# Two tiles normalised by ScalarE, and the keys of chunk 0 in halves of 256 tokens

### Which function is being tuned?

```python
x = x + attn(layernorm(x))      # linear attention with a feature map
x = x + ffn(layernorm(x))       # relu(u @ W1 + b1) @ W2 + b2

def attn(u):                    # 16 heads of 64
    q, k, v = split(u @ w_qkv.T)
    fm = lambda t: exp(t @ rf.T / 8 - norm(t))
    kv = einsum('bhnf,bhnd->bhfd', fm(k), v)
    den = einsum('bhnf,bhf->bhn', fm(q), fm(k).sum(2))
    return (einsum('bhnf,bhfd->bhnd', fm(q), kv) / (den + 1e-6)) @ w_out.T + b_out
```

### What was edited?

Tiles 0 and 1 are normalised by ScalarE, as `rstd * x + (-mean * rstd)`; VectorE writes the negated mean. The keys of chunk 0 are made in two halves of 256 tokens into the two halves of one PSUM bank, and are still copied out 512 wide. The key stage starts after two tiles, with the first halves of groups 0 and 1 around the transposes of tiles 2 and 3, and tile 6 is now transposed in chunk 0. x tiles 4 and 5 wait for key weight piece 3, tiles 6 and 7 for piece 5, tiles 8 to 15 for piece 7. Some `stats`, `norm`, `ln` and `ut` calls change places to suit.

```diff
             for g in range(4):
                 xload(g)
+            s.wait_ge(m_wk[3], 16)
             for g in range(4, 6):
                 xload(g)
-            s.wait_ge(m_wk[2], 16)
+            s.wait_ge(m_wk[5], 16)
             for g in range(6, 8):
                 xload(g)
-            s.wait_ge(m_wk[6], 16)
+            s.wait_ge(m_wk[7], 16)
             for g in range(8, 16):
                 xload(g)
...
             def kgroup(c, j, half=0):
                 b = j % 2
-                lo, w = (half * 256, 256) if c == 1 else (0, 512)
-                take(b)
-                if c == 0:
+                lo, w = (half * 256, 256) if c < 2 else (0, 512)
+                if c != 0 or half == 0:
+                    take(b)
+                if c == 0 and half == 0:
                     t.wait_ge(m_wk[j], 16)
-                if j == 0 and c == 1:
-                    t.wait_ge(a_ut, 6 + 2 * half)
-                elif j == 0:
-                    t.wait_ge(a_ut, 4 * c + 4)
+                if j == 0:
+                    t.wait_ge(a_ut, 4 * c + 2 + 2 * half if c < 2 else 4 * c + 4)
+                o = lo if c == 0 else 0
...
             def kstage(c):
+                if c == 0:
+                    kgroup(0, 0, 0)
+                    tr(2)
+                    kgroup(0, 1, 0)
+                    tr(3)
+                    busy(4)
+                    for j in range(8):
+                        if j >= 2:
+                            kgroup(0, j, 0)
+                        kgroup(0, j, 1)
+                        if j in (4, 6, 7):
+                            tr(4 + (4, 6, 7).index(j))
+                    return
                 if c == 1:
                     for j in range(8):
                         kgroup(1, j, 0)
                         if j in (2, 5):
-                            tr(6 + j // 5)
+                            tr(7 + j // 5)
                     nkprod(0, 4)
                     for j in range(8):
                         kgroup(1, j, 1)
-                        if j in (1, 2, 4, 5):
-                            tr(8 + (1, 2, 4, 5).index(j))
+                        if j in (1, 3, 5):
+                            tr(9 + j // 2)
                     return
...
-            for n in range(4):
-                tr(n)
-                busy((8, 8, 5, 5)[n])
+            tr(0)
+            busy(8)
+            tr(1)
+            busy(5)
             t.wait_ge(d_init, N_INIT)
...
+            def norm(n):
+                s.wait_ge(d_nm, n + 1)
+                s.wait_ge(a_rs, n + 1)
+                s.activation(out=nmr[:, n:n + 1], in_=nmean[:, n:n + 1], func=AF.Identity,
+                             scale=rstd[:, n:n + 1]).then_inc(a_nr, 1)
+                s.wait_ge(a_nr, n + 1)
+                s.activation(out=ub[n][:], in_=xt(n), func=AF.Identity, bias=nmr[:, n:n + 1],
+                             scale=rstd[:, n:n + 1]).then_inc(a_un, 1)
...
             ln(0)
+            norm(0)
             ln(1)
+            norm(1)
             ut(0)
             ln(2)
             ut(1)
...
             stats(0)
+            nmean_(0)
             v.wait_ge(m_id, 16)
             v.tensor_copy(ident[:], bias[:, 0:128]).then_inc(d_id, 1)
             stats(1)
-            norm(0)
+            nmean_(1)
             stats(2)
-            norm(1)
             stats(3)
             norm(2)
             norm(3)
```

More of the change, by code:

```diff
@@ L68, in build_nc @@
         rstd = sbuf("rstd", [128, 32], F32)
+        nmean = sbuf("nmean", [128, 2], F32)
+        nmr = sbuf("nmr", [128, 2], F32)
         nkl = sbuf("nkl", [128, 64], F32)
@@ L161, in build_nc @@
         d_wz = sem("dve_warm")
+        d_nm, a_nr, a_un = sem("dve_nmean"), sem("act_nmr"), sem("act_u")
         d_init, d_bn, d_mv, d_u, d_sk, d_kpre, d_ss, d_kz, d_kvb, d_sc, d_sq, d_rD, d_qs, d_m, d_x, d_o = [
@@ L200, in sp_prog @@
                     s.wait_ge(p_q, c * 8 + 8)
-                s.wait_ge(d_u, 16 + g + 1)
+                s.wait_ge(d_u, 14 + g + 1)
                 s.dma_start(out=uT[:, c * 4096:(c + 1) * 4096].rearrange("p (d t) -> p d t", d=8)
@@ L277, in tr @@
                 take(b)
-                t.wait_ge(d_u, n + 1)
+                if n < 2:
+                    t.wait_ge(a_un, n + 1)
+                else:
+                    t.wait_ge(d_u, n - 1)
                 for dc in range(8):
@@ L291, in kgroup @@
                 b = j % 2
-                lo, w = (half * 256, 256) if c == 1 else (0, 512)
-                take(b)
-                if c == 0:
+                lo, w = (half * 256, 256) if c < 2 else (0, 512)
+                if c != 0 or half == 0:
+                    take(b)
+                if c == 0 and half == 0:
                     t.wait_ge(m_wk[j], 16)
-                if j == 0 and c == 1:
-                    t.wait_ge(a_ut, 6 + 2 * half)
-                elif j == 0:
-                    t.wait_ge(a_ut, 4 * c + 4)
+                if j == 0:
+                    t.wait_ge(a_ut, 4 * c + 2 + 2 * half if c < 2 else 4 * c + 4)
+                o = lo if c == 0 else 0
                 for dc in range(8):
                     at = c * 4096 + dc * 512 + lo
-                    ins = t.matmul(bank(b)[:, 0:w], wkb[:, (j * 8 + dc) * 128:(j * 8 + dc + 1) * 128],
+                    ins = t.matmul(bank(b)[:, o:o + w], wkb[:, (j * 8 + dc) * 128:(j * 8 + dc + 1) * 128],
                                    uT[:, at:at + w], start=dc == 0, stop=dc == 7)
+                if c == 0 and half == 0:
+                    return
                 ins.then_inc(p_k, 1)
@@ L377, in kstage @@
                     kgroup(c, j)
-                    if c >= 2 and j == 1:
+                    if j == 1:
                         nkprod(c - 1, 4)
-                    if c == 0 and j in (3, 5):
-                        tr(4 + j // 5)
-                    elif c == 2 and j % 2 == 0:
+                    if c == 2 and j % 2 == 0:
                         tr(12 + j // 2)
@@ L614, in kstage @@
                         kcopy(0, j)
[L615 to L618, removed]
+                        if j in (3, 4, 6):
+                            ln(4 + (3, 4, 6).index(j))
+                        if j in (4, 6, 7):
+                            ut(4 + (4, 6, 7).index(j))
+                    ln(7)
                 elif c == 1:
@@ L621, in kstage @@
                         kcopy(1, j, 0)
-                        if j in (0, 4):
-                            ln(7 + j // 4)
                         if j in (2, 5):
-                            ut(6 + j // 5)
+                            ut(7 + j // 5)
+                        if j in (3, 6):
+                            ln(8 + j // 6)
                     nkrows(0)
-                    ln(9)
                     for j in range(8):
                         kcopy(1, j, 1)
[L630 to L633, removed]
+                        if j in (0, 2):
+                            ln(10 + j // 2)
+                        if j in (1, 3, 5):
+                            ut(9 + j // 2)
+                    ln(12)
                 else:
@@ L815, in kstage @@
                     sqk(0, 0)
+                    sqk(0, 1)
                     norm(4)
                     stats(5)
-                    sqk(0, 1)
+                    sqk(0, 2)
                     norm(5)
-                    sqk(0, 2)
                     stats(6)
                     sqk(0, 3)
+                    sqk(0, 4)
                     norm(6)
-                    sqk(0, 4)
                     stats(7)
                     sqk(0, 5)
+                    sqk(0, 6)
                     norm(7)
-                    sqk(0, 6)
                     sqk(0, 7)
@@ L832, in kstage @@
                     sqk(1, 0)
+                    sqk(1, 1)
                     norm(8)
-                    sqk(1, 1)
                     stats(9)
                     sqk(1, 2)
+                    sqk(1, 3)
                     norm(9)
-                    sqk(1, 3)
                     stats(10)
@@ L850, in kstage @@
                     sqk(1, 5, 1)
-                    norm(12)
                     sqk(1, 6, 1)
                     sqk(1, 7, 1)
+                    norm(12)
                 else:
@@ L980, in dve_prog, with nmean_ @@
             v.memset(ssb[:], 0.0).then_inc(d_init, 1)
+            def nmean_(n):
+                v.wait_ge(d_mv, n + 1)
+                v.tensor_scalar(out=nmean[:, n:n + 1], in0=mv[:, 2 * n:2 * n + 1], scalar1=-1.0, scalar2=1.0,
+                                op0=OP.mult, op1=OP.mult).then_inc(d_nm, 1)
             stats(0)
+            nmean_(0)
             v.wait_ge(m_id, 16)
```

### What did one profiled run look like?

One profiled execution on the slowest core, in us unless ns is written; L12 is line 12 of the kernel. 1 busy time (PEld: TensorE's weight loads), 2 busy tenths in 40 slices (PEclk: granted clock), 3 DMA queues, 4 the chain that ended last, 5 costly groups with the idle time before them and its releaser, 6 DMA issues.

```text
span 741.6 us, 10572 instructions; the slowest of 8 cores (739.9 to 741.6 us)
## 1 busy us (share of the span) xinstructions
PE 730.4 (98%) x3976; PEld 347.5 (47%) x3976; DVE 281.5 (38%) x402; ACT 208.9 (28%) x335; POOL 18.8 (3%) x38
## 2 busy tenths in 40 slices
PE   8989999999999999999999999999999999999998
PEld 3475555554444444444444444444444444444443
DVE  5386155564585866353013913013013013013013
ACT  3466344457444433210310310310310310310310
POOL 3010000000000000000000000000000000000000
PEclk9999999999999999999999999999999999999999
DMA  8993301726020337029433600042700000013014
GB/s 206 218 253 58 58 2 27 119 56 114 1 41 17 58 49 123 1 57 143 84 58 57 114 0 1 1 68 46 114 1 1 0 1 1 0 57 156 15 57 171
DMA packets 27168, 48.29 MB, mean 65 GB/s; under 512 B 18544, under 2 KB 18672, under 8 KB 24304
## 3 DMA queue, kind: packets, MB, share of 16 engines
q0 software_dynamic: 4896, 25.51, 21.2%
q1 hardware_dynamic: 22080, 22.04, 10.1%
q10 hardware_dynamic: 144, 0.07, 0.1%
HBM read 60.54 MB, written 8.39 MB: 93 GB/s over the span
## 4 chain that ended last, share of the span: by engine, by line
PE 95%; DVE 2%; issue 1%; DMA 1%; ACT 1%; DVEq 0%; ACTq 0%
PE P L523 30%; PE P L543 30%; PE P L464 8%; PE P L328 7%; PE P L476 7%; PE P L302 6%; PE P L342 1%; PE P L353 1%; PE P L438 1%; DMA xr<-x 1%; PE P L399 1%; DVE bnst L782 1%; PE T L280 1%; PE P L288 1%; DVE ub L796 0%
## 5 line engine op out<-in xcount | busy, mean ns | idle before, releaser
L974 DVE TENSOR_TENSOR xr<-xr,P 128x1024 f32<-128x1024 f32 x63 | 76.9, 1221 | 312.2 <-PE P L543 312.2
L523 PE MATMUL P<-uT,w_a 128*128 128x512 bf16 x512 | 112.3, 379 | 0.0
L523 PE MATMUL P<-uT,wo_bf 128*128 128x512 bf16 x512 | 111.2, 379 | 0.0
L730 ACT ACTIVATE h_odd<-P,b_sb 128x1024 bf16<-128x1024 f32 x32 | 35.7, 1115 | 182.4 <-PE P L523 182.4
L730 ACT ACTIVATE wq_bf<-P,b_sb 128x1024 bf16<-128x1024 f32 x32 | 35.6, 1114 | 158.2 <-PE P L523 158.2
L523 PEld LDWEIGHTS P<-uT,wo_bf 128*128 128x128 bf16 x512 | 50.0, 98 | 60.5
L523 PEld LDWEIGHTS P<-uT,w_a 128*128 128x128 bf16 x512 | 50.0, 98 | 60.4
L476 PE MATMUL P<-uT,wq_bf 128*128 128x512 bf16 x256 | 60.0, 379 | 0.0
L302 PE MATMUL P<-uT,wk_bf 128*128 128x512 bf16 (+1 forms) x320 | 58.3, 336 | 0.9 <-ACT k L601 0.7
L464 PE MATMUL P<-wo_bf,qp 128*128 128x512 bf16 x256 | 57.4, 379 | 0.4 <-issue 0.3
L328 PE MATMUL P<-wv_bf,uT 128*128 128x512 bf16 x256 | 57.8, 379 | 0.0
(11 more groups left out here) (85 smaller groups left out, 520.0 us busy)
## 6 DMA issues: line engine op xcount, KB each, us to landing
xr<-x SPq DMA_DIRECT2D x16, 512.0 KB, 9.6
w_a<-w POOLq DMA_DIRECT2D x8, 1024.0 KB, 13.2
out<-xr SPq DMA_DIRECT2D x15, 512.0 KB, 2.6
wo_bf<-w POOLq DMA_DIRECT2D x4, 1024.0 KB, 13.5
w_c<-w POOLq DMA_DIRECT2D x4, 1024.0 KB, 16.5
wk_bf<-wk POOLq DMA_DIRECT2D x8, 256.0 KB, 13.1
wv_bf<-wv POOLq DMA_DIRECT2D x2, 1024.0 KB, 14.4
wq_bf<-wq POOLq DMA_DIRECT2D x2, 1024.0 KB, 9.2
```

The source lines that it names most:

```text
L523: ins = t.matmul(bank(lo + r), w[:, (ic % 4) * 1024 + dc * 128:(ic % 4) * 1024 + (dc + 1) * 128], uT[:, ch * 4096 + dc * 512:ch * 4096 + ( ...
L730: s.activation(out=h[blk % 2][:, ic * 1024:(ic + 1) * 1024], in_=PP[(ic + 1) % 2][:], func=AF.Relu, bias=b1s[:, i:i + 1]).then_inc(a_h, 1)
L974: v.tensor_add(xt(g), xt(g), PP[lo // 2][:]).then_inc(d_o, 1)
```

### How long did it take before?

| what | value |
|---|---|
| median of 3 runs | 743.22 us (743.21 to 743.53) |
| the profiled execution, its own time | 743.45 us |
| its span, slowest core | 741.6 us (739.9 to 741.6 over the cores) |
| TensorE matmul busy | 730.4 us, 98% of the span |
| VectorE busy | 281.5 us, 38% |
| ScalarE busy | 208.9 us, 28% |
| granted TensorE clock | 9 or more tenths in every slice |
| x tiles, 512 KB each, median from issue to landing | 9.6 us |
| key weight pieces, 256 KB each, the same | 13.1 us |

### What was expected?

The prediction took TensorE, busy 98% of the span, as the bound; 1.5 us from earlier first keys plus about 0.8 from VectorE running ahead made 2.3 us saved, so 740.9 us, range 739.2 to 743.8.

### Did it help?

New time over old: 1.0065, so slower.

The changed kernel takes 748.12 us (median of 4 runs, 747.69 to 749.02) against 743.34 us before (4 runs): slower, ratio 1.0065, 95% interval 1.0049 to 1.0081. The profiled execution took 749.02 us, with spans of 743.3 to 747.1 us over the cores; the median core is at 744.4 us.

The account below looks back on a forecast made before the run.

Parts of the forecast that it names:

- first keys sooner, less two transposes and four fillers behind them: Start of chunk 0's keys: first keys 3.4 us sooner, less 1.9 us of transposes and fillers put behind, leaves 1.5 us.
- VectorE ahead, last gap closed: Before tile 11's transpose: VectorE's statistics and normalisation run 1 to 2 us ahead, closing part of the last gap, about 0.8 us.
- counter-case: Transfers: piece 3 lands near 24, tile 4 is transposed near 36.6, 4 us absorbed, 748 us; chance of slower 0.12.
- That ScalarE would have tile 1 by 13.5 to 14 us: Start of kernel: ScalarE normalises tile 1 near 13.5 to 14 us, no later than VectorE did at 14.3.
- the first keys would come near 16.7: Chunk 0: first keys need only tiles 0 and 1 and start at about 16.7 us, 3.4 us sooner.
- the condition that only holding tiles 4 and 5 back brings the first key pieces in time: Key weight transfers: piece 0 lands near 17.7 us at present; only holding back tiles 4 and 5 brings it earlier.
- the one on the transfers: Stated doubt: held-back tiles 4 and 5, then 6 and 7, land 6.0 to 14.7 us after their later issue.

### Why was the prediction wrong?

The forecast was 740.9 us, and the changed kernel took 748.12 against 743.34 before. The main cause: x tile 4 comes too late. Put behind key weight piece 3, it is issued at 19.56 us and lands at 28.99, and TensorE, which could transpose it at 27.7, stands idle for 5.27 us, until 32.97. Those issue points alone, put into the old kernel, gave 748.28 us against 743.11; taking the wait of tiles 4 and 5 out of the changed kernel gave 744.85 instead of 748.12.

The account on the slowest core of each, up to the second product for the key norms, after which TensorE has hardly any gap (681.0 us to the end in both). Besides those of the two kernels it uses the run with tiles 4 and 5 issued at once, in which tile 4 is in time, and the run with the wait filled with matmuls, in which the clock stays up:

| term | forecast, us | measured, us |
|---|---|---|
| first keys sooner, less two transposes and four fillers behind them | -1.5 | -1.73 (second stretch of keys at 20.15; in the old kernel, where 16 half-width matmuls of 1.74 us more stand behind that point, 20.14 + 1.74 = 21.88) |
| VectorE ahead, last gap closed | -0.8 | +0.1 (from there on 38.80 with tile 4 in time, 38.69 in the old kernel) |
| wait for tile 4 | in the counter-case only | +4.28 (5.27, of which 0.99 is there in the new order anyway) |
| half clock after the wait | none | +2.9 (matmuls 6.21 - 3.66 = 2.55; transpose 0.80 - 0.44 = 0.36) |
| sum | -2.3 | +5.5 to 5.6; the spans differ by 747.1 - 741.6 = 5.5 |

Point by point:

- That ScalarE would have tile 1 by 13.5 to 14 us, and that the first keys would come near 16.7 with 1.5 us left of it, was right: 13.67, 16.11 and 1.73 (over the eight cores the second stretch starts 1.6 us sooner on average). So was the condition that only holding tiles 4 and 5 back brings the first key pieces in time: the first keys wait for none there, and for 3.11 or 1.80 us on the slowest cores of the runs with those tiles issued at once.
- The step that failed is the one on the transfers. The prediction called their lateness a doubt, put it into a counter-case, and left it out of the sum. The profile before could have shown it: the eight key pieces were issued between 8.5 and 12.7 us, so piece 3 near 10.3 by our estimate, and landed no sooner than 9.2 us later; an x tile landed no sooner than 6.0 us after its issue. That puts piece 3 at 19.5 at best (measured 19.52) and tile 4 at 25.5; the 4.0 us from landing to transpose (28.99 to 32.97 in the changed kernel) make that 29.5, where the old kernel transposed it at 27.8. Tile 4 was late even in the best case, and the sum of 2.3 us had no term for it. The prediction's counter-case of 748 us was the measured time, but by luck, from another sum: it had piece 3 at 24 and the transpose at 36.6 (measured 19.5 and 33.0), took 4 us off again for later gaps, and had no term for the clock.
- No run supports the second term, the chain on VectorE that would run ahead by 0.8 us. With tile 4 in time the new order takes 38.80 us for what the old did in 38.69. The old last gap of 1.56 us is gone, but waits of 0.99, 0.83, 0.39 and 0.32 stand elsewhere, and TensorE's idle time in that stretch is 3.1 us against 3.4. In both programs each normalisation has a fixed place behind copies of ScalarE; that this is why is argued, no run tests it.
- The clock was not thought of. Filling the wait with 20 useless matmuls, with tile 4 about as late as before, brought 748.12 down to 745.34 us: these 2.8 us of the loss were mostly TensorE at 1.2 GHz after its idle stretch. Over the cores the path behind tile 4 took 1.3 to 2.9 us longer than at full clock, and the slowest core is the one with 2.9.
- Putting the x tiles back is no cure: 744.84 us with all issue points undone, 744.85 with those of tiles 4 and 5, still 1.7 over before. Now piece 0 lands after TensorE wants it (waits of 3.11, or of 1.80 and 0.64 us), and the early start is spent on that. On the slowest cores of both kernels the DMA engines are busy 0.94 to 1.11 of each stretch between 10 and 40 us, and in the orders of issue that were run with the new stages, x behind weights or weights behind x, something is late. An order in between, such as tile 4 behind piece 0 or 1, was not run. The Trainium skill, "DMA: Bandwidth & Descriptors", "Issuing engines are not separate DMA queues", says that transfers of all issuing engines run on the same 16 and interleave; the traces agree, for a change on SyncE's queue moved the landing of GpSimd's pieces by about 2 us (median from issue to landing 13.1 before, 10.8 after, on the slowest cores).
- Open: what the early start would be worth if no transfer were late. With key pieces of half the size, which leaves out half of every key's sum, the new stages took 742.73 us and the old ones 743.28, with intervals that overlap, and the slowest core of the former still waited 1.98 us for a piece. On core 0, which waits for none, the second product for the key norms starts 1.0 us sooner than on core 0 of the kernel before (57.84 against 58.80), in one trace of each.

### What carries over to other kernels?

Before a load is put behind another, work out its earliest landing, the landing of the one ahead plus the shortest time from issue to landing in the trace, and compare it with the moment its first consumer wants it, through all steps between. Where the DMA engines are busy all through the stage, as here, a new order of issue can bring one load forward and make another late; work out the landing of the one that is moved back, too. And price an idle stretch of TensorE with the clock after it: here the wait of 5.27 us on the slowest core cost 2.9 us more, and one of 5.32 us on another core 1.3.

### What did the runs show that was not expected?

- The length of a wait alone does not tell whether the clock falls. With all x tiles issued at their old points it fell on core 3 after a wait of 2.29 us (eight half-width matmuls in 1.74 us) and on core 1 after 3.11 us, but it stayed full on core 6 after 2.41 us (1.03 us for the same matmuls). With tiles 4 and 5 alone issued at once it stayed full after 2.34 us. Nor does the wait tell what the clock costs behind it: in the changed kernel a wait of 5.32 us on core 0 cost 1.3 us more, one of 5.27 us on core 3 cost 2.9.
- Halving the bytes of the key pieces shortened their shortest time from issue to landing only a little: 7.9 to 9.4 us over the cores in place of 8.9 to 9.9 with the new stages and tiles 4 and 5 issued at once, 7.6 to 10.2 in place of 9.2 to 10.5 in the old kernel. For whole pieces with only tiles 0 to 3 issued ahead of them, as in the changed kernel, it was 6.6 to 7.7 us, so taking two x tiles out of their way did more here than halving them.
- The slowest core is always one that gets its first x tile late. In each of the eight traces the statistics of that tile start 0.8 to 3.1 us later on one core of each pair (0 and 1, 2 and 3, 4 and 5, 6 and 7) than on the other, and the slowest core is one of the late ones; which core of a pair is late changes from trace to trace, and why stays open. Cores 0 and 1 of the kernel before:

```profile
5.12 1.28 DVE L782 BATCH_NORM_STATS2 bnst<-xr 128x6 f32<-128x512 f32 x2 [3.35 <-DMA xr<-x]
```

```profile
8.01 1.28 DVE L782 BATCH_NORM_STATS2 bnst<-xr 128x6 f32<-128x512 f32 x2 [6.23 <-DMA xr<-x]
```
